# Block reads one chunk earlier, an evenly spaced last batch, and shifted statistics steps in a fused normalise-attend kernel

## The chip, the cores and the metric

One core of one Trainium2 chip runs the whole program. The metric is the device time of one execution in microseconds (us). Engines: TensorE (PE, with its weight loads as PEld), VectorE (DVE), ScalarE (ACT), GpSimd (POOL) and SyncE (SP), which here only issues transfers. The 16 DMA engines serve the transfers of all queues.

## What is computed

The input x has 8 batches of 200 x 288 tokens with 128 channels, float32. Each batch is normalised over 32 groups of 4 channels (mean and variance over all of its 57,600 tokens), and every normalised token attends to 128 fixed patterns:

```
pat_k  = pattern @ Wk.T + bk
qry    = gn(x) @ Wq.T + bq
weight = softmax(pat_k . qry / sqrt(128))     # over the 128 patterns
out    = x + weight @ pattern
```

The output can't start before the statistics of its batch are complete, since they fold into the 128 x 128 matrix that x is multiplied by (M_sb) and the bias (bias_sb).

## The kernel before, in words

**Units.** A batch is 50 chunks of 576 KB (128 partitions x 9 tokens x 128 channels). A chunk is 3 steps, a step is 3 tiles of 128 tokens. So there are 150 steps in a batch and 1200 in all; below, "step k" is counted within its batch. `a` is a chunk's number in its batch, `w` its number over all batches.

**PE, one slot per step (L646 to L654).** In slot s, PE turns x of step s from token-major to channel-major (turn_x, L598, 3 transposes), forms the logits of step s-1 (L618), turns the shifted logits of step s-3 (L626) and mixes the patterns for step s-4 (L633).

**DVE, per step (L523 to L550).** The largest logit of each token (L469), the shift by it (L476), the reciprocal of the sum (L485) for three steps earlier. Into these steps are laid 160 BATCH_NORM_STATS instructions (L423) per batch, on the next batch: five pairs of slabs, 32 groups each, spread evenly from the step STATS_FROM[p] to STATS_FROM[p+1] (STATS_FROM_FIRST in batch 0). ACT takes the turned x from PSUM (L368), exponentiates (L382) and scales (L375). POOL adds x to the result (L353). ACT also issues the stores (L388).

**Turned in blocks.** For some chunks PE does no turn_x. Instead x is read a second time from memory with the 32 x 32 blocks already in their turned places (read_blocks, L290 to L300, four DMAs of 144 KB with runs of 128 bytes), and DVE turns within the blocks (turn_blocks, L494, one STREAM_TRANSPOSE per step). ACT has no copy to make for such a step either. in_blocks (L176) picks the chunks: a % 5 == 3 from chunk 16 on, and in the last batch every even a above 0, 24 chunks. turn_step (L205) says at which step DVE does it: 4i-10 steps after the chunk's first step (i = 0, 1, 2), in the last batch 2i-5. DVE waits for the four DMAs in its first turn of a chunk (L492). Two buffers (raw_sb) take such chunks in batches 0 to 6, four places of the slab area (no longer needed) in the last.

**SP's queue (L302 to L312)** is one list in order. For chunk w: wait until the output of chunk w is stored (L251), refill its place (L268 a slab piece of the next batch, where a < 10; else L248 the x of chunk w + 8), then a slab piece of the next batch (load_ahead, from a = 6 on, L272 to L283; each new slab waits for the statistics of the pair whose place it takes, L242), then the block read of chunk w + READ_LEAD = w + 9 if that chunk is one of the blocks. Whatever SP waits for holds up everything behind it.

```
b, a = divmod(w, CHUNKS)
return w >= BLOCKS_FROM and (a % 2 == 0 and a > 0 if b == B - 1 else a % 5 == 3)
```

The start of the program (the first 98 us) loads batch 0, takes its statistics and forms its matrix; the change does not touch it.

Of the kernel before, what the change touches and what calls it, by code (L numbers as in the profile page):

```python
# [12 lines left out]
GROUP_CHUNK = 3  # L13
CHUNK_T = TILES * GROUP_CHUNK
SLAB_CHUNKS = 5
# [4 lines left out]
CHUNKS = SLABS * SLAB_CHUNKS  # L20
HELD = (SLABS - HELD_FROM) * SLAB_CHUNKS
AGAIN = CHUNKS - HELD
XBUFS = 8
STEPS = CHUNKS * GROUP_CHUNK
# [6 lines left out]

BLOCK = 32
BLOCKS = P // BLOCK
RAWS, LAST_RAWS = 2, 4
READ_LEAD = 9
BLOCKS_FROM = 16


TURNED_AHEAD = HELD * GROUP_CHUNK
STATS_FROM_FIRST = (0, 36, 61, 85, 110, 134)  # L40
RING_READ_LEAD = 3
LOWEST = -3.0e38

# [3 lines left out]
STORE_LAG = 7  # L47
STORES = HELD + XBUFS

STATS_FROM = (0, 29, 55, 81, 108, 134)  # L50
AHEAD_FROM = 6
SUM_AT, MEAN_AT, SQUARES_AT, MOMENTS_AT, SCALE_AT = 137, 139, 142, 144, 147
POOL_VARIANCES_AT, POOL_SQUARES_AT, POOL_RSTD_AT = 133, 136, 141
NORM_PE, NORM_DVE, NORM_POOL = 3, 9, 4
# [2 lines left out]
def program(nc, x, pattern, Wq, bq, Wk, bk, out):  # L57
    B, H, W_, C = x.shape
# [16 lines left out]
    with ExitStack() as ctx:  # L75
        def sb(name, shape, dt=F32):
            return ctx.enter_context(nc.sbuf_tensor(name, shape, dt))

        def sem(name):
            return ctx.enter_context(nc.semaphore(name))  # L80

        slab = sb("slab", [P, SLAB_BUFS, SLAB_CHUNKS, CHUNK_T * C])
        x_sb = sb("x_sb", [P, XBUFS, CHUNK_T * C])
        raw_sb = sb("raw_sb", [P, RAWS, CHUNK_T * C])
# [54 lines left out]
        x_loaded = [sem(f"x_loaded{i}") for i in range(XBUFS)]  # L139
# [18 lines left out]
        def wait_group(eng, done, g):  # L158
            if g >= 0:
                eng.wait_ge(done, g + 1)  # L160

        def input_chunk(a):

            return AGAIN + a if a < HELD else a - HELD
# [11 lines left out]
        def in_blocks(w):  # L176

            b, a = divmod(w, CHUNKS)
            return w >= BLOCKS_FROM and (a % 2 == 0 and a > 0 if b == B - 1 else a % 5 == 3)


        by_blocks = [w for w in range(B * CHUNKS) if in_blocks(w)]
        block_number = {w: n for n, w in enumerate(by_blocks)}
        first_last = sum(w < (B - 1) * CHUNKS for w in by_blocks)
# [7 lines left out]
        def raw_of(n):  # L192

            i = raw_place(n)[0]
            return raw_sb[:, i, :] if i < RAWS else slab[:, 0, i - RAWS, :]

        def raw_reader(n):

# [5 lines left out]

        def turn_step(w, i):  # L205

            return w * GROUP_CHUNK + (2 * i - 5 if w >= (B - 1) * CHUNKS else 4 * i - 10)


        turns = {turn_step(w, i): (w, i) for w in by_blocks for i in range(GROUP_CHUNK)}  # L210
# [23 lines left out]
        @block.sync  # L234
        def _(sp):
            def load_piece(b, j, i):
                buf = j % SLAB_BUFS
                sp.dma_start(slab[:, buf, i, :],  # L238
                             x_chunks[b * CHUNKS + j * SLAB_CHUNKS + i]).then_inc(slab_loaded[buf], 16)

            def wait_pair(b, p):
                sp.wait_ge(pair_used, b * PAIRS + p + 1)  # L242

            def load_again(r):

                b, i = divmod(r, AGAIN)
                if b < B:
                    sp.dma_start(x_sb[:, r % XBUFS, :], x_chunks[b * CHUNKS + i]).then_inc(x_loaded[r % XBUFS], 16)  # L248

            def wait_stored(w):  # L250
                sp.wait_ge(out_stored[w % STORES], (w // STORES + 1) * 16)  # L251

            for j in range(SLABS):
                if j >= SLAB_BUFS:
                    wait_pair(0, (j - SLAB_BUFS) // 2)
                for i in range(SLAB_CHUNKS):
                    load_piece(0, j, i)
            for j in range(HELD_FROM - SLAB_BUFS):
                wait_pair(0, (j + SLAB_BUFS) // 2)
                for i in range(SLAB_CHUNKS):  # L260
                    load_piece(1, j, i)

            def refill(w):

                b, a = divmod(w, CHUNKS)
                if a < HELD:
                    if b + 1 < B:
                        load_piece(b + 1, HELD_FROM - SLAB_BUFS + a // SLAB_CHUNKS, a % SLAB_CHUNKS)  # L268
                else:
                    load_again(b * AGAIN + a - HELD + XBUFS)  # L270

            def load_ahead(b, a):  # L272

                at = a - AHEAD_FROM
                if at < 0 or at >= HELD_FROM * SLAB_CHUNKS:
                    return
                j, i = SLAB_BUFS + at // SLAB_CHUNKS, at % SLAB_CHUNKS
                to = b + 1 + j // SLABS
                if to >= B:
                    return  # L280
                if i == 0:
                    wait_pair(b + 1, (j - SLAB_BUFS) // 2)
                load_piece(to, j % SLABS, i)  # L283

            def load_first(i):

                wait_group(sp, logits_ready, i * GROUP_CHUNK + GROUP_CHUNK - 1)
                load_again(i)

            def read_blocks(w):  # L290

                n = block_number[w]
                wait_group(sp, logits_ready, raw_reader(n) * GROUP_CHUNK + GROUP_CHUNK - 1)
                b, a = divmod(w, CHUNKS)
                blocks = x_chunks[b * CHUNKS + input_chunk(a)].rearrange(
                    "(i p) (t j c) -> j p t i c", i=BLOCKS, j=BLOCKS, c=BLOCK)
                for j in range(BLOCKS):
                    sp.dma_start(  # L298
                        raw_of(n)[j * BLOCK:(j + 1) * BLOCK, :].rearrange("p (t i c) -> p t i c", i=BLOCKS, c=BLOCK),
                        blocks[j]).then_inc(blocks_read[raw_place(n)[0]], 16)  # L300

            for i in range(RING_READ_LEAD):  # L302
                load_first(i)
            for w in range(B * CHUNKS):
                b, a = divmod(w, CHUNKS)
                if w + RING_READ_LEAD < XBUFS:
                    load_first(w + RING_READ_LEAD)
                wait_stored(w)
                refill(w)
                load_ahead(b, a)  # L310
                if w + READ_LEAD in block_number:
                    read_blocks(w + READ_LEAD)  # L312

        @block.gpsimd
        def _(pool):
            pool.memset(part_weight[:, :], 1.0 / half_count).then_inc(pool_const, 1)
            pool.memset(ident[:, :], 0.0).then_inc(pool_const, 1)
            pool.memset(mean_w[:, :], 1.0 / (P * means)).then_inc(pool_const, 1)
            pool.memset(minus_half[:, :], -0.5).then_inc(pool_const, 1)
            pool.wait_ge(pool_const, 4)  # L320
            pool.affine_select(out=ident[:, :], in_=ident[:, :], compare_op=ALU.not_equal, fill=1.0,
                               base=0, pattern=[[-1, P]], channel_multiplier=1).then_inc(pool_const, 1)

            def own_variances(b):
                pool.wait_ge(norm_dve, b * NORM_DVE + 1)
                own = stats[:, :, :, :].rearrange("p g s (h f) -> p g (s h) f", f=3)[:, :, :, 2]
                weight = part_weight[:, :].unsqueeze(2).broadcast_to((P, NG, means))
                pool.tensor_tensor(spread[:, :, :], own, weight, ALU.mult).then_inc(norm_pool, 1)

            def squares(b):  # L330
                pool.wait_ge(norm_dve, b * NORM_DVE + 3)
                pool.tensor_tensor(dev2[:, :, :], dev[:, :, :], dev[:, :, :], ALU.mult).then_inc(norm_pool, 1)
                pool.wait_ge(norm_pool, b * NORM_POOL + 2)
                pool.tensor_tensor(spread[:, :, :], spread[:, :, :], dev2[:, :, :], ALU.add).then_inc(norm_pool, 1)

            def inverse_std(b):
                pool.wait_ge(norm_dve, b * NORM_DVE + 7)
                pool.tensor_tensor(rstd[:, :], var_eps[:, :], minus_half[:, :], ALU.pow).then_inc(norm_pool, 1)

            own_variances(0)  # L340
            squares(0)
            inverse_std(0)
            for g in range(G):
                b, k = divmod(g, STEPS)
                if b + 1 < B:
                    if k == POOL_VARIANCES_AT:
                        own_variances(b + 1)
                    if k == POOL_SQUARES_AT:
                        squares(b + 1)
                    if k == POOL_RSTD_AT:  # L350
                        inverse_std(b + 1)
                wait_group(pool, scaled, g)
                pool.tensor_tensor(group_columns(g), group_columns(g), y_sb[:, g % RING, :],  # L353
                                   ALU.add).then_inc(added, 1)
# [49 lines left out]
        def _(dve):  # L404
# [91 lines left out]
            def stats_due(b, k):  # L496


                begin = STATS_FROM if b else STATS_FROM_FIRST
                if b + 1 >= B or k >= begin[PAIRS]:  # L500
# [180 lines left out]
```

## Time and profile before

| | |
|---|---|
| median of 3 runs | 2452.63 us (2448.41 to 2455.84) |
| the profiled execution's own time | 2451.48 us |
| its span, first to last instruction | 2449.3 us |
| PE busy | 2348.3 us, 96% |
| DVE busy | 2286.1 us, 93% |
| ACT busy | 1947.5 us, 80% |
| POOL busy | 1230.1 us, 50% |
| mean DMA rate | 294 GB/s |
| packets under 512 B | 443,408 of 587,528 |

Busy shares are averages over the span. A row of the groups of instructions gives the count, the busy time, the mean in ns of one, and the idle time of its engine just before it with what ended that idle time. The granted clock is that of PE as a share of full speed.

### The profile page before, as it was taken

How to read it: one execution, taken by the hardware profiler on the slowest of the kernel's cores; microseconds unless marked ns; L12 is line 12 of the kernel's file. 1: busy time of each engine (PE TensorE's matmuls, PEld its weight loads, DVE VectorE, ACT ScalarE, POOL GpSimd, SP SyncE). 2: the span in 40 equal slices, each digit the busy share in tenths (PEclk: the TensorE clock that was granted, in tenths of full speed). 3: DMA queues.
4: the chain of work that ended last, by engine and by line, in shares of the span. 5: the costliest groups of instructions: out<-in, count | busy, mean ns of one | idle time of the engine just before them, and what ended most of it. 6: DMA issues, size and time to landing. Idle time of an engine off the chain costs nothing.

```text
span 2449.3 us, 71044 instructions
## 1 busy us (share of the span) xinstructions
PE 2348.3 (96%) x20853; PEld 2326.5 (95%) x20853; DVE 2286.1 (93%) x11231; ACT 1947.5 (80%) x5728; POOL 1230.1 (50%) x1241
## 2 busy tenths in 40 slices
PE   0699999999999999999999999999999999999998
PEld 0599999999999999999999999999999999999998
DVE  6899999999999999999999999999999999988897
ACT  0487878888888888888888888888788878888887
POOL 0154545555555555555455555555455545555555
PEclk9899999999999999999999999999999999999999
DMA  9789999899979999899997999989999899787995
GB/s 391 291 296 302 333 294 293 252 328 329 328 256 296 320 313 323 250 294 328 323 325 239 315 327 325 300 251 311 321 314 292 264 312 322 230 225 200 272 274 183
DMA packets 587528, 719.10 MB, mean 294 GB/s; under 512 B 443408, under 2 KB 443792, under 8 KB 587152
## 3 DMA queue, kind: packets, MB, share of 16 engines
q1 hardware_dynamic: 528832, 478.42, 66.0%
q10 hardware_dynamic: 58320, 236.15, 24.6%
q8 instruction: 177, 2.90, 0.5%
q14 instruction: 199, 1.63, 0.2%
HBM read 478.54 MB, written 235.93 MB: 292 GB/s over the span
## 4 chain that ended last, share of the span: by engine, by line
PE 90%; DMA 3%; SPq 2%; DVE 2%; issue 1%; ACT 0%; POOL 0%; POOLq 0%; DVEq 0%; ACTq 0%
PE mix_ps L633 32%; PE logit_ps L618 31%; PE turn_ps L626 15%; PE xT_ps L598 11%; SPq L298 2%; DVE stats L423 2%; DMA slab<-in_x_dram 2%; DMA raw_sb<-in_x_dram 1%; SPq L238 0%; DMA out_dram<-x_sb 0%; ACT y_sb L375 0%; DVE shift_sb L476 0%; PE logit_ps L577 0%; ACT prob_sb L382 0%; DVE logit_ps L469 0%
## 5 line engine op out<-in xcount | busy, mean ns | idle before, releaser
L353 POOL TENSOR_TENSOR x_sb<-x_sb,y_sb 128x384 f32<-128x384 f32 x960 | 964.8, 1005 | 877.6 <-ACT y_sb L375 877.6
L375 ACT ACTIVATE y_sb<-mix_ps,rsum 128x128 f32<-128x128 f32 x3600 | 1062.0, 366 | 283.8 <-DVE rsum L485 241.6
L469 DVE CUSTOM_DVE_ANT_0 logit_ps<-logit_ps,bias_sb 128x128 f32<-128x128 f32 x3600 | 939.6, 315 | 82.5 <-PE logit_ps L618 63.7
L633 PE MATMUL mix_ps<-pat_aug,prob_sb 128*128 128x129 f32 x7200 | 1008.0, 276 | 7.4 <-ACT prob_sb L382 3.0
L633 PEld LDWEIGHTS mix_ps<-pat_aug,prob_sb 128*128 128x128 f32 x7200 | 899.2, 192 | 18.4 <-issue 12.4
L618 PE MATMUL logit_ps<-M_sb,xT_sb 128*128 128x128 f32 x5382 | 749.7, 275 | 11.0 <-DVE shift_sb L476 11.0
L618 PEld LDWEIGHTS logit_ps<-M_sb,xT_sb 128*128 128x128 f32 x5382 | 672.8, 192 | 12.2 <-DVE shift_sb L476 12.2
L476 DVE TENSOR_TENSOR shift_sb<-logit_ps,top 128x384 f32<-128x384 f32 x1200 | 643.5, 536 | 18.2 <-DVE top L469 0.9
L423 DVE BATCH_NORM_STATS2 stats<-slab 128x6 f32<-128x360 f32 x1280 | 651.5, 519 | 4.2 <-DMA slab<-in_x_dram 4.2
L382 ACT ACTIVATE prob_sb<-turn_ps 128x384 f32<-128x384 f32 x1200 | 600.6, 500 | 18.2 <-PE turn_ps L626 18.2
L626 PE MATMUL turn_ps<-ident,shift_sb 128*128 128x128 f32 x3600 | 590.4, 273 | 0.0
L368 ACT ACTIVATE xT_sb<-xT_ps 128x384 f32<-128x384 f32 x897 | 443.8, 495 | 122.5 <-PE xT_ps L598 100.7
L469 DVE DVE_READ_ACCUMULATOR2_ANT top<- 128x1 f32 x3600 | 502.0, 139 | 0.0
L626 PEld LDWEIGHTS turn_ps<-ident,shift_sb 128*128 128x128 f32 x3600 | 435.2, 142 | 0.0
L598 PE MATMUL xT_ps<-ident,x_sb 128*128 128x128 f32 x2205 | 361.5, 273 | 0.0
L353 POOL TENSOR_TENSOR slab<-slab,y_sb 128x384 f32<-128x384 f32 x240 | 241.2, 1005 | 226.9 <-ACT y_sb L375 226.9
L598 PEld LDWEIGHTS xT_ps<-ident,x_sb 128*128 128x128 f32 x2205 | 266.2, 142 | 0.0
L485 DVE RECIPROCAL rsum<-mix_ps 128x3 f32<-128x3 f32 x1200 | 201.5, 168 | 3.3 <-PE mix_ps L633 2.3
L618 PE MATMUL logit_ps<-M_sb,raw_sb 128*128 128x128 f32 x1242 | 173.0, 275 | 0.0
L618 PEld LDWEIGHTS logit_ps<-M_sb,raw_sb 128*128 128x128 f32 x1242 | 155.2, 192 | 0.0
L598 PE MATMUL xT_ps<-ident,slab 128*128 128x128 f32 x576 | 97.4, 282 | 54.2 <-DMA slab<-in_x_dram 53.7
L494 DVE STREAM_TRANSPOSE raw_sb<-raw_sb 128x384 f32<-128x384 f32 x201 | 115.1, 573 | 25.5 <-DMA raw_sb<-in_x_dram 25.3
(53 smaller groups left out, 360.6 us busy)
## 6 DMA issues: line engine op xcount, KB each, us to landing
slab<-in_x_dram SPq DMA_DIRECT2D x400, 576.0 KB, 7.5
x_sb<-in_x_dram SPq DMA_DIRECT2D x320, 576.0 KB, 6.0
out_dram<-x_sb ACTq DMA_DIRECT2D x320, 576.0 KB, 5.8
out_dram<-slab ACTq DMA_DIRECT2D x80, 576.0 KB, 4.4
raw_sb<-in_x_dram SPq DMA_DIRECT2D x268, 144.0 KB, 6.3
slab<-in_x_dram SPq DMA_DIRECT2D x96, 144.0 KB, 6.0
Wk_sb<-in_L_conv_Wk_dram ACTq DMA_DIRECT2D x1, 64.0 KB, 4.3
pat_aug<-in_L_conv_pattern_dram ACTq DMA_DIRECT2D x1, 64.0 KB, 5.4
```

The source lines that it names most:

```text
L353: pool.tensor_tensor(group_columns(g), group_columns(g), y_sb[:, g % RING, :], ALU.add).then_inc(added, 1)
L368: act.activation(x_columns(g), xT_ps[:, e % BANKS, 0:TILES * P], ACT.Copy).then_inc(x_cols, 1)
L375: last = act.activation(tile(y_sb, g % RING, t), tile(mix_ps, g % BANKS, t, C, W1), ACT.Copy, scale=rsum[:, g % RING, t:t + 1])
L382: act.activation(prob_sb[:, g % RING, :], turn_ps[:, g % BANKS, 0:TILES * P], ACT.Exp).then_inc(probs, 1)
L423: done = dve.bn_stats(stats[:, group, p, :], view[:, :, :, group, :])
L469: last = dve.tensor_tensor_reduce(own, own, bias_sb[:, :], 1.0, LOWEST, ALU.add, ALU.max, top[:, g % RING, t:t + 1])
L476: dve.tensor_tensor(shift_sb[:, g % RING, :].rearrange("p (t k) -> p t k", t=TILES), logit_ps[:, g % BANKS, 0:TILES * K].rearrange("p (t k ...
L485: dve.reciprocal(rsum[:, g % RING, :], sums).then_inc(recips, 1)
L598: last = pe.transpose(tile(xT_ps, e % BANKS, t), x_now[:, t * C:(t + 1) * C], ident[:, :])
L618: last = pe.matmul(tile(logit_ps, g % BANKS, t), x_columns(g)[:, t * P:(t + 1) * P], M_sb[:, b % 2, :], start=True, stop=True)
L626: last = pe.transpose(tile(turn_ps, g % BANKS, t), tile(shift_sb, g % RING, t), ident[:, :])
L633: last = pe.matmul(tile(mix_ps, g % BANKS, t, W1, W1), tile(prob_sb, g % RING, t), pat_aug[:, :], start=True, stop=True)
```

## The change

- READ_LEAD becomes 10: SP issues the block read of chunk w + 10 after the refills of chunk w.
- In the last batch the chunks with a % 5 in (0, 2, 4), without a = 0, are turned in blocks: 29 chunks, not 24. Their 87 turns are laid at steps 1, 2, 4, 6, 7, 9, 11, 12, 14 of every 15 (three in five steps), 3 to 6 steps before their use. Their buffers are six slab places, not four.
- The statistics of the next batch begin at other steps: pair 1 at step 27 (29), pair 2 at 53 (55), pair 3 at 80 (81), pair 4 at 108 (108); in batch 0 at 33, 58, 83, 109 (36, 61, 85, 110).
- In batch 0, the slab pieces are loaded from a = 7 on, not 6.
- POOL waits, ahead of its first addition to a chunk turned in blocks, until that chunk's x has been loaded.

```diff
-RAWS, LAST_RAWS = 2, 4
-READ_LEAD = 9
+RAWS, LAST_RAWS = 2, 6
+READ_LEAD = 10
+
+LAST_TURNED = (0, 2, 4)
+LAST_GROUPS = len(LAST_TURNED) * GROUP_CHUNK
...
-STATS_FROM_FIRST = (0, 36, 61, 85, 110, 134)
+STATS_FROM_FIRST = (0, 33, 58, 83, 109, 134)
...
-STATS_FROM = (0, 29, 55, 81, 108, 134)
-AHEAD_FROM = 6
+STATS_FROM = (0, 27, 53, 80, 108, 134)
+AHEAD_FROM, AHEAD_FROM_FIRST = 6, 7
...
-            return w >= BLOCKS_FROM and (a % 2 == 0 and a > 0 if b == B - 1 else a % 5 == 3)
+            return w >= BLOCKS_FROM and (a % 5 in LAST_TURNED and a > 0 if b == B - 1 else a % 5 == 3)
...
-            return raw_sb[:, i, :] if i < RAWS else slab[:, 0, i - RAWS, :]
+            return raw_sb[:, i, :] if i < RAWS else slab[:, (i - RAWS) // SLAB_CHUNKS, (i - RAWS) % SLAB_CHUNKS, :]
...
-            return w * GROUP_CHUNK + (2 * i - 5 if w >= (B - 1) * CHUNKS else 4 * i - 10)
+            if w < (B - 1) * CHUNKS:
+                return w * GROUP_CHUNK + 4 * i - 10
+            e = (block_number[w] - first_last) * GROUP_CHUNK + i
+            return (B - 1) * STEPS + 1 + e * 5 * GROUP_CHUNK // LAST_GROUPS
...
-                at = a - AHEAD_FROM
+                at = a - (AHEAD_FROM if b else AHEAD_FROM_FIRST)
...
+                w = g // GROUP_CHUNK
+                if w in block_number and w % CHUNKS >= HELD and g % GROUP_CHUNK == 0:
+
+                    r = b * AGAIN + w % CHUNKS - HELD
+                    pool.wait_ge(x_loaded[r % XBUFS], (r // XBUFS + 1) * 16)
                 wait_group(pool, scaled, g)
```

## Rows read from the trace of the kernel before

**Rows 1.** Busy time by stretch: us, then busy per engine, granted clock, DMA share, GB/s

```profile
400.00:693.00 293.00, 292.33 (x2622) 290.95 (x2621) 281.90 (x1401) 245.23 (x720) 153.56 (x155) 1.00 0.93 303
2243.00:2398.00 155.00, 155.00 (x1398) 155.00 (x1398) 138.84 (x720) 126.20 (x382) 84.99 (x85) 1.00 0.97 267
```

**Rows 2.** Timeline of PE, last batch, first instruction of three slots: start, length

```profile
2302.78 0.49 PE L626 MATMUL turn_ps<-ident,shift_sb 128*128 128x128 f32 x3
2304.78 0.49 PE L626 MATMUL turn_ps<-ident,shift_sb 128*128 128x128 f32 x3
...
2306.44 0.49 PE L626 MATMUL turn_ps<-ident,shift_sb 128*128 128x128 f32 x3
```

**Rows 3.** The groups of instructions: the turning within blocks in batches 0 to 6

```profile
L494 DVE STREAM_TRANSPOSE raw_sb<-raw_sb 128x384 f32<-128x384 f32 x201 | 115.1, 573 | 25.5 <-DMA raw_sb<-in_x_dram 25.3
```

**Rows 4.** Timeline of DVE: the four longest of those waits, in brackets

```profile
186.12 0.58 DVE L494 STREAM_TRANSPOSE raw_sb<-raw_sb 128x384 f32<-128x384 f32 x1 [4.75 <-DMA raw_sb<-in_x_dram]
...
337.76 0.58 DVE L494 STREAM_TRANSPOSE raw_sb<-raw_sb 128x384 f32<-128x384 f32 x1 [4.75 <-DMA raw_sb<-in_x_dram]
...
1721.68 0.58 DVE L494 STREAM_TRANSPOSE raw_sb<-raw_sb 128x384 f32<-128x384 f32 x1 [3.31 <-DMA raw_sb<-in_x_dram]
...
2017.57 0.58 DVE L494 STREAM_TRANSPOSE raw_sb<-raw_sb 128x384 f32<-128x384 f32 x1 [3.12 <-DMA raw_sb<-in_x_dram]
```

**Rows 5.** Who waited for whom, whole span: us in total, times, longest

```profile
PEld logit_ps L618 <- DVE shift_sb L476: 13.0, 6, 3.7
```

**Rows 6.** Timeline of PE around the first two of those waits

```profile
182.32 0.49 PE L626 MATMUL turn_ps<-ident,shift_sb 128*128 128x128 f32 x3
...
194.12 0.49 PE L626 MATMUL turn_ps<-ident,shift_sb 128*128 128x128 f32 x3
...
333.93 0.49 PE L626 MATMUL turn_ps<-ident,shift_sb 128*128 128x128 f32 x3
...
343.26 0.49 PE L626 MATMUL turn_ps<-ident,shift_sb 128*128 128x128 f32 x3
```

**Rows 7.** Busy time by stretch, columns as in rows 1, after the first wait

```profile
188.00:192.00 4.00, 3.72 (x21) 3.52 (x20) 3.02 (x13) 3.33 (x11) 2.00 (x2) 0.62 1.01 408
```

**Rows 8.** SP's own waits between 145 and 168 us

```profile
SPq L238 <- DVE stats L423: 11.9, 1, 11.9
```

**Rows 9.** Timeline of SP: issues ahead of three late block reads

```profile
167.62 14.35 SPq L298 DMA_DIRECT2D raw_sb<-in_x_dram  x4
...
314.05 0.43 SPq L238 DMA_DIRECT2D slab<-in_x_dram  x1
...
325.55 8.10 SPq L298 DMA_DIRECT2D raw_sb<-in_x_dram  x4
...
1999.06 0.65 SPq L238 DMA_DIRECT2D slab<-in_x_dram  x1
...
2003.74 10.97 SPq L298 DMA_DIRECT2D raw_sb<-in_x_dram  x4
```

**Rows 10.** DMA queues between 2243 and 2398 us: packets, MB, share of 16 engines

```profile
q1 hardware_dynamic: 69396, 24.58, 69.7%
q10 hardware_dynamic: 4032, 16.52, 26.8%
```

**Rows 11.** Timeline of SP, last batch: the block read of chunk 30

```profile
2299.36 7.91 SPq L298 DMA_DIRECT2D slab<-in_x_dram  x4
```

**Rows 12.** DMA issues at 2305.2 us, its fourth DMA: size, us from issue to landing

```profile
slab<-in_x_dram SPq DMA_DIRECT2D x1, 144.0 KB, 5.6
```

**Rows 13.** Timeline of DVE: the first turn of chunk 30 (step 85)

```profile
2321.68 0.57 DVE L494 STREAM_TRANSPOSE slab<-slab 128x384 f32<-128x384 f32 x1
```

**Rows 14.** Timeline of SP, batch 6: the refill of chunk 3, a piece of slab 3

```profile
1901.74 0.33 SPq L238 DMA_DIRECT2D slab<-in_x_dram  x1
```

**Rows 15.** Timeline of DVE, batch 6: the statistics of step 27

```profile
1922.27 0.53 DVE L423 BATCH_NORM_STATS2 stats<-slab 128x6 f32<-128x360 f32 x1
```

**Rows 16.** The instructions on the slab tile: from issue to landing, all its transfers

```profile
DMA to landing us min/median/max: 2.7/6.5/18.4
```

## The prediction, made before the changed kernel ran

> **What bounds the kernel now.** I first read busy time by stretch [rows 1]. In batch 1 PE is busy for 292.33 of 293 us, in the middle of the last batch for all of 155, at full granted clock. So PE sets the pace, and a change is worth what it takes off PE's slots or out of PE's waits. But the DMA engines are near their limit too, at a share of 0.93 and 0.97. The second view is PE's timeline [rows 2]: from one turn_ps group to the next it is 2.00 us where the slot has three x transposes, and 1.66 where it has none (chunk turned in blocks); three transposes are 0.33 us. With 120 and 30 such slots a middle batch would take 290 us; batch 1, takes 293 [rows 1]. What lies between is in the third view: who waited for whom.
>
> There DVE waits 25.3 us for block reads in batches 0 to 6, in 17 waits [rows 3], of which four make 15.9 [rows 4]. PE is hit through the shifted logits: 13.0 us of idle time in six waits [rows 5]. Idle is not all that it loses. From 182.32 to 194.12 there are three slots, 6.0 us, done in 11.8; from 333.93 to 343.26 two slots, 4.0 us, in 9.33 [rows 6]. So the two waits of 4.75 us cost 5.8 and 5.3 us. Behind the first the granted clock was 0.62 over 4 us [rows 7], a mix of the two levels 1.2 and 2.4 GHz; there the restart was slow as well as late. In the last batch no turn waits for its read.
>
> **Term 1, the last batch: -5.0 us.** 29 chunks instead of 24 are turned in blocks: 15 slots fall from 2.00 to 1.66. 15 x 0.33 = 5.0 us, all on the path, as long as PE stays the bound. Three things have to cover that.
> DVE: 15 more transposes of 573 ns [rows 3]. Between 2243 and 2398 it is busy 138.84 of 155 us [rows 1]; with a tenth more of the 85 steps (8.5 x 0.573 = 4.9) in a stretch 2.8 us shorter that is 144 of 152, 94%. In batch 1 it is at 281.9 of 293, 96%, and PE hardly waits. Cost nothing; if the cover went, up to the 8.6 us of the transposes.
> ACT loses 15 copies and has room (126 of 155 us).
> DMA: this is the tight one, see term 3.
>
> **Term 2, the late block reads: -17 us.** The read of chunk w+10 now goes out behind the refills of chunk w, one chunk (5.4 to 5.9 us) earlier in SP's order. What does it pass? The wait for the store of the next chunk, one x load and one slab piece, which now stand behind its four DMAs. For the raw buffer it asks that chunk w's logits are done, and chunk w is already stored by then; no new wait. Can it be earlier at each of the four places?
> Wait 2: the read was issued at 325.55, behind the store wait that follows the issue ending at 314.48; it could go out 11.0 us earlier and was 4.75 late [rows 4, 9]. Wait 4: it was issued at 2003.74, the place one chunk ahead was free at 1999.71; 4.0 us for 3.12 [rows 4, 9]. Wait 3 had more room than wait 4. Wait 1 is of another kind: SP stood for 11.9 us until the statistics of pair 0 were done, at step 36 [rows 8], then had eight slab pieces to issue at once, and the four reads took 14.35 us to be accepted [rows 9]. The changed kernel asks for that pair a chunk later and has it ready at step 33, three slots (6 us) sooner. So the jam mostly goes.
> The gain: 13.0 us of idle time [rows 5], and 4.3 more for the first two waits (5.8 + 5.3 lost against 3.4 + 3.4 idle). That is 17.3 us; the lesser waits lose PE a few tenths each. I take 17, since one or two may remain where others are cured. Lower end: 8.5. Upper end: 19.5.
>
> **Term 3, DMA in the last batch: 0 us.** Between 2243 and 2398 us, 28 chunks are stored, 28 loaded and 14 read in blocks at a share of 0.97: 150.4 us of all 16 engines, 26.8 per five chunks [rows 1]. A store costs 26.8% of 155 / 28 = 1.48 us, so, with loads at the same, a block read costs (108.0 - 41.5) / 14 = 4.75 us [rows 10]. Bounds for it: 1.48, as an ordinary load of the same bytes, and 7.7 if the loads cost nothing. The change adds half a block read per five chunks: 26.8 + 2.4 = 29.2 us, in a time in which PE does five chunks in 9 x 1.67 + 6 x 2.00 = 27.0 us. DMA falls behind by 2.2 us per five chunks, and over the 30 chunks for which SP has both kinds of work, by 13 us.
> Against it stands the slack. The read of chunk 30 has its last DMA in issue at about 2305.1, landed 5.6 us later at 2310.7, and is first turned at 2321.68 [rows 11 to 13]: 11.0 us to spare. The new order adds 5.4; a chunk turned 6 steps ahead and not 5 gives back 1.8. 14.6 us remain for 13, so it just holds, and the reads end with chunk 39. I take 0; at 7.7 us per read the deficit is 22 and the loss 7.4.
> The packets behind that price are of 128 bytes. The Trainium skill, DMA: Bandwidth & Descriptors, "Why small descriptors are slow (HBM only)", charges about three cycles of overhead per packet, which for 128 bytes in 32-byte beats is 7 cycles for 4; as an estimate 1.75 times a load, 2.6 us, and 28.1 us per five chunks. The trace's 4.75 us is dearer than that page's count, so the sum goes by the trace; by either it is 0.
>
> **Small edits.** The steps of the statistics: between two starts there are 32 statistics and about 5 turns; the densest stretch before had 37 in 26 steps (29 to 55), the new first one 37 in 27. No cost. The new POOL wait (one per chunk in blocks) stands ahead of one addition; POOL is busy 85 of 155 us [rows 1] and x of a chunk lands before PE would have needed it, at least five steps ahead of POOL. Behind it are only the additions, and ACT's scaling three steps on. No cost; if x came late it would be late for PE's neighbours first.
>
> **Sum.** -5 - 17 - 0 = -22 us. The profiled execution took 2451.5 us, 1.2 below the median; 2429.5 for it, 2431 for the median. Ends: 2426 to 2436.
>
> **Rivals.**
> A, *the bunching moves along*. SP's queue is held by stores that are themselves slowed by the burst of each block read. If the burst moves, the stores it slows move with it, and the read finds the same full queue. For it: 7 to 14 us to get four DMAs accepted [rows 9]. Against it: the turn's own due step does not move. Half the waits stay: 2431 + 8.5 = 2439.
> B, *DMA bounds the last batch*. It decides once a block read costs more than 5.3 us (26.8 + 2.65 - 27.0 = 2.43 per five chunks, times 6 = 14.6). DVE then waits for blocks late in the last batch, and its steps and PE with it. Price: up to 7.4 us, 2438. The rule of the Trainium skill that supports it is in the same page under "Issuing engines are not separate DMA queues": ACT's stores and SP's reads run on the same 16 engines and interleave, so more reads slow the very stores on which SP waits.
> C, *slower: slab 3 comes late*. The read of chunk 13 now stands ahead of the refill of chunk 4, the last piece of slab 3, whose pair is due at step 27. In batch 6 the piece of chunk 3 is out at 1902.1 [rows 14]; statistics of step 27 run at 1922.27 [rows 15]. If the read took the longest issue seen, 14.35 us [rows 9], and the piece then the longest landing, 18.4 [rows 16], it would be there at 1934.8, 12.6 us late, on DVE and so on PE, in six batches. At half of that, 6.3 x 6 = 38 us, less 22: 2468. It decides from 3.7 us late (landing after 1926). Against it: with an issue of 8 us and a landing of 6.5 it is there at 1916.6.
> D, *it does not do what it says*: the waits return in other places, as many as before, and eat term 1. 2452.
>
> **Chances.** Forecast 0.68, A 0.13, B 0.10, C 0.04, D 0.05. The range takes in A and B with their scatter and the forecast's own low end: 2424 to 2445. A measurement here can tell some 0.3%, 7 us, from no change, so below 2445.3 is faster: the forecast, B and most of A, 0.86; D and the rest of A 0.10 for the same; C 0.04.
>
> **What the changed profile should show.** DVE's waits for raw_sb: a few us, not 25.3; none near 186 us. PE idle for the shift: under 3 us, not 13.0. SP's wait for the statistics in batch 0 under 3 us. 897 - 15 = 882 copies to xT_sb and 87 turns on slab. The last batch 5 us shorter, by its 150 slots 63 x 2.00 + 87 x 1.67 = 271 us (78 and 72 of them before, 276). DMA share in its middle 0.98 or more, with the slack of the block reads shrinking from chunk to chunk but not used up. Wrong would be: waits of DVE on slab in the last batch (B), on the statistics' slabs at steps 27 to 30 (C), or raw_sb waits of 10 us and more (A).

## The result and the profile after

The changed kernel takes 2423.19 us (median of 4 runs, 2422.68 to 2423.61) against 2452.8 for the kernel before (2448.41 to 2455.84): a ratio of 0.9881, interval 0.9863 to 0.9898, 29.6 us less. The forecast was 2431, in a range from 2424: right in direction, too small by a quarter, and just outside its range. The profiled execution went from a span of 2449.3 to 2421.8 us, 27.5 less.

The instructions of the turn within blocks, in the profile after (count, duration min/median/max, first and last start):

```profile
L505 DVE STREAM_TRANSPOSE raw_sb<-raw_sb x201: 565/573/577, 182.3 to 2127.3; 128x384 f32<-128x384 f32 x101
L505 DVE STREAM_TRANSPOSE slab<-slab x87: 569/573/577, 2145.1 to 2403.0; 128x384 f32<-128x384 f32 x87
its engine sat idle before it (us, times) until:
who waited for it (us, times):
```

Both lists of waits are empty: of the 25.3 us of [rows 3, 4] nothing is left. The wait of [rows 5], 13.0 us in six times, is down to one of 0.8, at the start of batch 0 (view of who waited for whom):

```profile
PEld logit_ps L629 <- DVE shift_sb L487: 0.8, 1, 0.8
```

Busy time of stretches of the same kind as [rows 1], batch 1 and the middle of the last batch:

```profile
400.00:693.00 293.00, 292.60 (x2629) 291.72 (x2628) 282.42 (x1405) 246.41 (x723) 154.32 (x155) 1.00 0.95 306
2232.00:2388.00 156.00, 156.00 (x1406) 155.95 (x1406) 143.55 (x749) 124.16 (x382) 87.34 (x87) 1.00 1.03 274
```

SP's wait for the statistics in batch 0, 11.9 us before [rows 8], was expected under 3 us; between 145 and 168 us it is

```profile
SPq L244 <- DVE stats L434: 4.1, 1, 4.1
```

PE is still the bound, DVE rose to 92% in the last batch, and the DMA share there to 1.03: full. How near that is to harm is seen in SP's and DVE's timelines, for chunks 22 and 47 of the last batch. SP's four issues, then DVE's first turn:

```profile
2225.35 9.14 SPq L304 DMA_DIRECT2D slab<-in_x_dram  x4
...
2253.07 0.57 DVE L505 STREAM_TRANSPOSE slab<-slab 128x384 f32<-128x384 f32 x1
...
2371.45 7.76 SPq L304 DMA_DIRECT2D slab<-in_x_dram  x4
...
2388.06 0.57 DVE L505 STREAM_TRANSPOSE slab<-slab 128x384 f32<-128x384 f32 x1
```

The landings of their fourth DMAs, from the DMA issues at 2233.8 and at 2377.5 us:

```profile
slab<-in_x_dram SPq DMA_DIRECT2D x1, 144.0 KB, 4.0
...
slab<-in_x_dram SPq DMA_DIRECT2D x1, 144.0 KB, 6.8
```

Chunk 22 is there at 2237.7, 15.4 us before its turn; chunk 47 at 2384.2, 3.9 us before, the least slack of the batch. The lag that term 3 spoke of is real: between these two it is 2.3 us per five chunks (2.2 forecast), though it doesn't grow evenly (chunks 27, 32, 37 and 42 have 10.5, 9.4, 10.0 and 8.1 us). In batches 0 to 6 the block reads are all in time, but some just so: the smallest slack there is 1.5 us (batch 6, chunk 33).

A third saving, which the prediction had left out, is in the view of who waited for whom, in the row of PE's weight loads for the mix. Before:

```profile
PEld mix_ps L633 <- issue: 12.4, 36, 0.4
```

and after:

```profile
PEld mix_ps L644 <- issue: 9.0, 27, 0.4
```

Nine gaps fewer. They can be placed by taking the time from each step's first turn_ps to the next one's. Call a slot fast if it has no x transposes (1.67 us, not 2.00). Behind the three fast slots of a chunk in blocks, a gap of 0.37 us stood 5 times in each of batches 1 to 6 (behind steps 9, 39, 54, 99, 114), and now stands 3 times (39, 54, 114). In batch 0 there were 2 such gaps and now there are 5. So of 32 gaps 23 are left; the row's few others stand elsewhere.

Summed over all 1200 slots, the slots' total fell by 27.6 us: 4.9 in the last batch (273.8 to 269.0), 20.0 at slots with a late read and 3.3 at the gaps of 0.37, less 0.8 at step 2 of batch 0, a loss that comes and goes between runs. These add up to 27.4.

### The profile page after: what moved, and what is told of

Read it like the earlier page. It is cut to its first block, busy times and chain, and to the rows that moved or that the text cites. A ratio compares the mean times of both kernels' runs of the same rounds, so it can differ in the third digit from the quotient of the medians.

```text
span 2421.8 us, 71034 instructions
## 1 busy us (share of the span) xinstructions
PE 2333.7 (96%) x20808; PEld 2317.9 (96%) x20808; DVE 2288.1 (94%) x11246; ACT 1943.3 (80%) x5713; POOL 1229.6 (51%) x1241
## 4 chain that ended last, share of the span: by engine, by line
PE 95%; DVE 2%; DMA 2%; issue 0%; SPq 0%; ACT 0%; POOL 0%; POOLq 0%; DVEq 0%; ACTq 0%
PE mix_ps L644 33%; PE logit_ps L629 33%; PE turn_ps L637 16%; PE xT_ps L609 12%; DVE stats L434 2%; DMA slab<-in_x_dram 2%; SPq L244 0%; PE logit_ps L588 0%; DVE shift_sb L487 0%; ACT y_sb L386 0%; DVE logit_ps L480 0%; PE logit_ps L595 0%; ACT prob_sb L393 0%; PE logit_ps L582 0%; DVE rsum L496 0%
## 5 line engine op out<-in xcount | busy, mean ns | idle before, releaser
L629 PE MATMUL logit_ps<-M_sb,xT_sb 128*128 128x128 f32 x5292 | 735.5, 275 | 0.0
L629 PEld LDWEIGHTS logit_ps<-M_sb,xT_sb 128*128 128x128 f32 x5292 | 660.5, 192 | 0.0
L379 ACT ACTIVATE xT_sb<-xT_ps 128x384 f32<-128x384 f32 x882 | 436.0, 494 | 124.3 <-PE xT_ps L609 102.4
L609 PE MATMUL xT_ps<-ident,x_sb 128*128 128x128 f32 x2169 | 354.9, 273 | 0.0
L609 PEld LDWEIGHTS xT_ps<-ident,x_sb 128*128 128x128 f32 x2169 | 261.2, 141 | 0.0
L609 PEld LDWEIGHTS xT_ps<-ident,slab 128*128 128x128 f32 x567 | 68.1, 144 | 60.8 <-issue 53.9
```

What stands on the lines that cost most here:

```text
L379: act.activation(x_columns(g), xT_ps[:, e % BANKS, 0:TILES * P], ACT.Copy).then_inc(x_cols, 1)
L609: last = pe.transpose(tile(xT_ps, e % BANKS, t), x_now[:, t * C:(t + 1) * C], ident[:, :])
L629: last = pe.matmul(tile(logit_ps, g % BANKS, t), x_columns(g)[:, t * P:(t + 1) * P], M_sb[:, b % 2, :], start=True, stop=True)
```

## Experiments

The experiments were run in three groups of four (in the order below). The kernels of a group share a chip and the runs of the kernel before, whose medians were 2450.2, 2453.8 and 2450.7 us, within 2444 to 2471; the changed kernel's eight runs, on two chips, lie within 2 us. So the kernels that differ from it in one part are read against its 2422.83 us. The second and third group had no run of the changed kernel beside them, so there the comparison is between chips, and the sums by slots are given as a second reading. The time given first for each is the median.

**after_again**, no edit.

> The changed kernel again, beside the next three, as their mark. Its median was 2423.2 us and should be within 1 us of that. Every theory says the same.

2422.83 us, ratio 0.9894 (0.9879 to 0.9909). The mark for what follows.

**lead9**: one part undone.

```diff
-READ_LEAD = 10
+READ_LEAD = 9
```

> Everything of the change but READ_LEAD, which is 9 again. Theory L (the lead cures the late block reads): by PE's slots the late reads lost 20.0 us in the profiled execution before, 5.8 of them at the first wait of batch 0, which the batch-0 edits cure alone; so 10 to 14 us come back, 2433 to 2437, with 8 us or more of DVE waits for raw_sb. Rival S (the earlier statistics unblock SP, and this cures the reads): 2423 to 2426, with no such waits.

2442.87 us (10 runs, 2438.34 to 2455.32), ratio 0.9979 (0.9961 to 0.9996): +20.0 us, more than expected. The waits of DVE and of PE for DVE's shift, and of DVE between 2240 and 2440 us, in the last batch:

```profile
DVE raw_sb L505 <- DMA raw_sb<-in_x_dram: 22.1, 18, 3.5
PEld logit_ps L629 <- DVE shift_sb L487: 12.2, 9, 2.4
...
DVE slab L505 <- DMA slab<-in_x_dram: 3.5, 4, 1.2
```

The first two are back as in [rows 3, 5], in other batches than before (three of over 3 us, in batches 3, 4 and 5). S falls. In this profile the last batch loses by it too: DVE waits for its block reads four times, and by slots the batch is 1.9 us longer; some 18 us more are lost in batches 3 to 6. At the first place of batch 0 nothing waits: the read of chunk 18 lands 2.6 us before its turn, where it had been 4.75 us late [rows 4]. The scatter is back as well: 17 us between its runs, 1.4 in the changed kernel. Where the late reads fall, and how late they are, differs from run to run.

**first_old**: batch 0 undone.

```diff
-STATS_FROM_FIRST = (0, 33, 58, 83, 109, 134)
+STATS_FROM_FIRST = (0, 36, 61, 85, 110, 134)
-AHEAD_FROM, AHEAD_FROM_FIRST = 6, 7
+AHEAD_FROM, AHEAD_FROM_FIRST = 6, 6
```

> Everything of the change but batch 0, whose statistics steps are 36, 61, 85, 110 and whose slab pieces start at a = 6 again. Theory J (SP's wait for pair 0 in batch 0 and the jam behind it made the first late read): the wait of some 12 us is back, the read of chunk 18 is late by some us although it is asked for one chunk earlier, 3 to 6 us come back, 2426 to 2429. Rival (the lead alone would have been enough there): within 1 us of the changed kernel, 2422.5 to 2424.

2422.73 us, ratio 0.9893 (0.9876 to 0.9909): no difference. SP's own wait between 145 and 168 us, and its timeline there:

```profile
SPq L244 <- DVE stats L434: 11.9, 1, 11.9
```

```profile
153.12 14.81 SPq L244 DMA_DIRECT2D slab<-in_x_dram  x6
167.98 11.08 SPq L304 DMA_DIRECT2D raw_sb<-in_x_dram  x4
```

The wait of [rows 8] is back to the tenth, and the issue of the read begins at 168 as in [rows 9]. But it is taken in 11.1 us, not 14.4, and nothing waits for it: it lands 0.4 us before its turn. So J's price is wrong: beside the longer lead, behind two slab pieces fewer, the batch-0 edits bring nothing that can be measured (by slots they even cost 0.9 us, most of it three more gaps of 0.37). J's cause is not refuted. With the batch-0 edits this read has 2.6 us to spare at a lead of 9 (lead9) and 7.0 at 10 (the changed kernel); without them it is 4.75 and 4.0 us late at 9 (the kernel before, before_last) and within 0.5 us of its turn at 10 (here and in before_lead10). SP's wait and the pieces behind it did make it late; either edit alone is enough.

**last_old**: the last batch undone (every even chunk, turns at 2i-5, four buffers).

```diff
-RAWS, LAST_RAWS = 2, 6
+RAWS, LAST_RAWS = 2, 4
...
-            return w >= BLOCKS_FROM and (a % 5 in LAST_TURNED and a > 0 if b == B - 1 else a % 5 == 3)
+            return w >= BLOCKS_FROM and (a % 2 == 0 and a > 0 if b == B - 1 else a % 5 == 3)
...
```

> Everything of the change but the last batch, where every even chunk is turned in blocks at the old steps (24 chunks). Theory (a slot without x transposes is 0.33 us shorter and nothing else changes): +4.9 us, 2428. Rival (DMA or DVE took part of it): +2 to +4 us.

2428.33 us, ratio 0.9917 (0.9902 to 0.9932): +5.5 us; by slots the last batch is 4.9 longer. Term 1 holds.

**stats_old**: the statistics of batches 1 to 6 undone.

```diff
-STATS_FROM = (0, 27, 53, 80, 108, 134)
+STATS_FROM = (0, 29, 55, 81, 108, 134)
```

> Everything of the change but STATS_FROM, which is 0, 29, 55, 81, 108, 134 again in batches 1 to 6. Theory N (PE loses 0.37 us at the first slot with x transposes after a chunk in blocks whenever DVE has a statistic as well as the third turn of that chunk in one step; the old steps do that 5 times a batch, the new ones 3 times): 12 more such losses, +4.4 us, 2427 to 2428. Rival P (the 0.37 us gaps are the fetching of PE's instructions and come where they come): no more of them than in the changed kernel, 2423 to 2424. Rival S (the earlier pair 0 unblocks SP): waits of SP for statistics of 1 to 3 us a batch return, and some DVE waits for raw_sb with them.

2428.08 us, ratio 0.9896 (0.9878 to 0.9913): +5.3 us. The gaps of the mix, and one wait in the last batch:

```profile
PE xT_ps L609 <- DMA x_sb<-in_x_dram: 1.9, 1, 1.9
PEld mix_ps L644 <- issue: 13.2, 38, 0.4
```

The row now has 38 gaps, and in batches 1 to 6 those of 0.37 us stand at the steps where they stood before; each of those batches is 0.5 to 0.8 us longer, 4.0 in all. P falls: with as many instructions on PE they went with the statistics. Besides, in the profiled execution, the slowest of the four, PE waited once for an x load near the end, which cost 3.7 us over two slots. Its last batch is programmed as that of the changed kernel, so the margin there is not always kept. The four runs lie at 2427.0, 2427.1, 2429.05 and 2429.8 us, and the lower two are 4.2 above the changed kernel, as N has it. No DVE wait for raw_sb came back, so S falls again.

**no_stat_at_third**: in the rule that spreads the statistics, the third turn of a chunk counts as two.

```diff
-                turn = [first + at in turns for at in range(span)]
+                turn = [(turns[first + at][1] // 2 + 1 if first + at in turns else 0) for at in range(span)]
```

> The changed kernel with the statistics laid so that a step with the third turn of a chunk has none; the other steps take them, 160 per batch as before. Theory N: the 23 losses of 0.37 us go (5 in batch 0, 3 in each of six batches), -8.5 us, 2414 to 2416. Rival P: nothing changes, 2423 to 2424. Rival (a denser step elsewhere does the same harm): 2420 to 2425, with the gaps at other slots.

2413.42 us, ratio 0.9836 (0.9819 to 0.9852): -9.4 us against the changed kernel, and

```profile
PEld mix_ps L644 <- issue: 1.6, 6, 0.4
```

All 23 gaps of 0.37 us are gone, 8.3 us by slots; the rest of this profile's gain is mostly at the first steps of batch 0, which differ between executions of one kernel. The same moment in both traces shows the way. The changed kernel, batch 1, steps 36 to 38 (DVE's statistic behind the third turn, its next reciprocal, ACT's scaling and exponential, PE's mix):

```profile
463.20 0.49 DVE L434 BATCH_NORM_STATS2 stats<-slab 128x6 f32<-128x360 f32 x1
...
464.59 0.49 PE L637 MATMUL turn_ps<-ident,shift_sb 128*128 128x128 f32 x3
465.21 0.17 DVE L496 RECIPROCAL rsum<-mix_ps 128x3 f32<-128x3 f32 x1
465.48 0.89 ACT L386 ACTIVATE y_sb<-mix_ps,rsum 128x128 f32<-128x128 f32 x3 [0.84 <-DVE rsum L496]
...
466.24 0.50 ACT L393 ACTIVATE prob_sb<-turn_ps 128x384 f32<-128x384 f32 x1
466.26 0.49 PE L637 MATMUL turn_ps<-ident,shift_sb 128*128 128x128 f32 x3
...
466.89 0.91 PE L644 MATMUL mix_ps<-pat_aug,prob_sb 128*128 128x129 f32 x6
```

and without that statistic:

```profile
460.95 0.49 PE L637 MATMUL turn_ps<-ident,shift_sb 128*128 128x128 f32 x3
461.25 0.18 DVE L496 RECIPROCAL rsum<-mix_ps 128x3 f32<-128x3 f32 x1
...
461.52 0.88 ACT L386 ACTIVATE y_sb<-mix_ps,rsum 128x128 f32<-128x128 f32 x3 [0.41 <-DVE rsum L496]
...
462.28 0.50 ACT L393 ACTIVATE prob_sb<-turn_ps 128x384 f32<-128x384 f32 x1
...
462.66 0.49 PE L637 MATMUL turn_ps<-ident,shift_sb 128*128 128x128 f32 x3
...
462.99 0.84 PE L644 MATMUL mix_ps<-pat_aug,prob_sb 128*128 128x129 f32 x6
```

From PE's turn to the reciprocal it is 0.62 us above and 0.30 below; ACT takes scaling and exponential in order, so the exponential ends 0.48 behind PE's next turn above and 0.12 below, and the mix, due 0.33 behind that turn, starts at 0.63 and at 0.33. A fast slot has no slack for one more 0.49 us on DVE. The profile puts the gap down to issue, but the mix waits for ACT's exponential, which ended 0.15 us before it; where the gaps are larger, in the next experiment, the profile names it. That the statistic makes the gap is shown by moving it; the way through reciprocal, scaling and exponential (theory R below) is read from the two timelines.

**stat_at_third**: the opposite (weights 1, 2, 0 for a chunk's three turns).

```diff
-                turn = [first + at in turns for at in range(span)]
+                turn = [((1, 2, 0)[turns[first + at][1]] if first + at in turns else 0) for at in range(span)]
```

> The opposite: the steps with the third turn always have one or two statistics, 9 places in each of batches 1 to 6 and 6 in batch 0 (23 places in the changed kernel). Theory N: 60 losses instead of 23, 37 x 0.37 = +13.7 us, about 2437, more if two statistics cost more than one. Rival P: 2423 to 2424.

2452.42 us, ratio 0.9998 (0.9987 to 1.001): +29.6 us, twice what N gave. In batches 1 to 6 every third-turn step now costs, and where it has two statistics the loss is 0.29 + 0.51 in two slots (1.9 us of the profiled execution are again a late x load in the last batch):

```profile
PEld mix_ps L644 <- ACT y_sb L386: 16.9, 34, 0.8
PE mix_ps L644 <- ACT prob_sb L393: 12.9, 49, 0.6
PEld mix_ps L644 <- issue: 10.9, 29, 0.4
```

The same amount of work on the same engines, moved by some steps, spans 39 us between this kernel and the one before it.

**last_4of5**: more block reads in the last batch.

```diff
-RAWS, LAST_RAWS = 2, 6
+RAWS, LAST_RAWS = 2, 8
-LAST_TURNED = (0, 2, 4)
+LAST_TURNED = (0, 1, 2, 4)
```

> The changed kernel with four of five chunks of the last batch turned in blocks (39 chunks, eight buffers), to find where DMA binds. Theory D0 (DMA has room: a block read costs no time of its own): 30 more slots fall by 0.33 us, -10 us, 2413. Theory D1 (a block read takes 4.75 us of all 16 engines, worked out from the queues' shares before): 26.8 + 1.5 x 4.75 = 33.9 us per five chunks against 26.0 of PE, 7.9 x 6 = 47 us behind less some 15 of slack, +32 - 10 = +22 us, 2445, with DVE waiting for the block reads on slab. In between if the read costs less: 2 us less per read is 18 us less in all.

2449.21 us, ratio 0.9976 (0.9952 to 0.9999): +26.4 us. D0 falls. The waits between 2240 and 2430 us:

```profile
PEld xT_ps L609 <- DMA x_sb<-in_x_dram: 13.5, 4, 4.1
PE xT_ps L609 <- DMA x_sb<-in_x_dram: 12.8, 4, 3.9
PEld logit_ps L629 <- issue: 4.8, 9, 0.6
PE logit_ps L629 <- DVE slab L505: 2.8, 6, 0.5
```

Two losses are in it. The x loads come late for PE, four times: 22.4 us over the slots in question (D1 had 32 and expected DVE to wait; here every block read is in time, and it is the loads behind them that are late). That is more than the 13.5 us of idle time because PE came back slowly: in the stretches behind the four waits, 3.4 or 6.8 us long, the granted clock was 0.50, the lower level (1.2 GHz). One of them, in the columns of [rows 1]:

```profile
2325.00:2328.40 3.40, 3.40 (x18) 3.40 (x17) 1.91 (x9) 1.85 (x5) 1.00 (x1) 0.50 0.96 249
```

And some turns are laid too near their use, 9.4 us by slots, which is this experiment's own making. The second lengthens PE's five chunks from 26.0 to 27.1 us. As a coarse estimate, 22.4 us with the 15 of slack that D1 assumed fit (26.8 + 1.5 R - 27.1) x 6 for R = 4.4 us per block read, near the 4.75 of the prediction.

**before_lead10**: READ_LEAD 10 in the kernel before, nothing else.

> The kernel before with READ_LEAD 10 and nothing else. Going back to 9 in the changed kernel cost 20.0 us. Theory L: the lead alone takes out the late reads of batches 0 to 6, so about -20 us, 2430 to 2434, with no waits of DVE for raw_sb, at the first place in batch 0 too. Rival S (it needs the earlier statistics beside it): -5 to -12 us, with some of those waits left.

2430.93 us, ratio 0.9891 (0.9838 to 0.9944), -19.8 us. L again, from the other side. SP still waits 12.5 us for the statistics in batch 0. One read is late, that of chunk 18, and PE loses nothing by it:

```profile
182.82 0.58 DVE L494 STREAM_TRANSPOSE raw_sb<-raw_sb 128x384 f32<-128x384 f32 x1 [0.51 <-DMA raw_sb<-in_x_dram]
```

The scatter goes with the late reads: 1.6 us between the runs of this kernel, 27 between those of the kernel before.

**before_last**: the new last batch alone, with POOL's wait for x, nine chunks ahead.

> The kernel before with only the new last batch (29 chunks in blocks at the new steps, six buffers, POOL's wait for x), read nine chunks ahead. Theory (15 slots shorter by 0.33 us, DMA room just enough): -5 us against the kernel before, 2446 to 2449. Theory D1 adds that with one chunk less of lead the slack of some 4 us at the end of the batch is gone, so that DVE waits for slab or PE for x_sb late in the last batch: -1 to -4 us.

2448.24 us, ratio 0.9982 (0.9954 to 1.001): not clear of the noise, since the late reads' scatter lies over it (2440.95 to 2458.93). In its profile the last batch is 4.9 us shorter by slots and nothing waits there; DVE's waits for raw_sb are 29.1 us in 19. POOL's new wait shows nowhere. The changed kernel without that wait was not run, so its price rests on this absence alone.

**recip_first**: in third-turn steps the reciprocal ahead of turn and shift.

```diff
+                third = g in turns and turns[g][1] == 2 and g < (B - 1) * STEPS
+                if third:
+                    reciprocal(g - RECIP_LAG)
...
-                if g >= RECIP_LAG:
+                if g >= RECIP_LAG and not third:
                     reciprocal(g - RECIP_LAG)
```

> The changed kernel, but in the 67 steps with the third turn of a chunk (batches 0 to 6) DVE takes the reciprocal before the turn and the shift, not after. Nothing is moved off DVE. Theory R (the 0.37 us are the way DVE's late reciprocal, ACT's scaling, ACT's exponential, PE's mix): the 23 losses go or shrink, -4 to -8 us, 2415 to 2419. Rival (DVE is late with the shift, and PE waits for that): the shift comes later by 0.17 us or more, the losses grow, 2423 to 2427.

2449.06 us, ratio 0.9971 (0.9947 to 0.9994): +26.2 us, against both. Its waits:

```profile
DVE rsum L496 <- PE mix_ps L647: 12.9, 50, 1.5
...
PEld mix_ps L647 <- ACT y_sb L386: 12.2, 25, 0.6
```

At that point the sum it inverts isn't there; DVE stands for PE's mix, and is later with all that follows. It tells nothing for or against R; R rests on the two timelines above.

**dense_start**: no_stat_at_third and four more chunks (1, 6, 11, 16) in blocks in the last batch.

> The kernel without a statistic beside a third turn, and in the last batch chunks 1, 6, 11 and 16 turned in blocks as well (33 in all, eight buffers), where DMA still has room: no x is loaded in the first ten chunks. Against that kernel's 2413.4: if only the later part of the batch is bound by DMA, 12 slots fall by 0.33 us, -4 us, 2409 to 2410. If the 19 us of DMA work that four more block reads are pushes the later ones back past their slack of some 4 us, +5 to +10 us, 2418 to 2423.

Their turns are spaced anew as well (from three steps before the batch on). 2409.84 us, ratio 0.9806 (0.9762 to 0.985): 3.6 us less than no_stat_at_third, and 3.6 by slots. It beats the kernel before by 41 us and the changed one by 13.

## Why the prediction was right and wrong

- **What bounds the kernel**: right. PE's slots and waits account for 27.4 of the 27.5 us between the two profiles.
- **Term 1, -5.0**: right. 4.9 by slots, 5.5 +/- 1 by the runs. DVE, ACT and POOL covered it as said.
- **Term 2, -17**: right in mechanism, too small. The lead is worth 20.0 taken out and 19.8 put in. The working took idle time plus the excess of the first two waits, and gave the other fifteen "a few tenths". By slots the four long waits had cost 16.7 and the rest 3.3, together 20.0 in the very trace that was read. The step of taking off some for "one or two that may remain" had no row behind it either; none remained. The reason given for wait 1, SP's wait for the statistics of batch 0, holds, but the edits made for it were not needed: the lead alone is enough (first_old), as they alone would have been (lead9). SP's wait there came to 4.1 us, not under 3.
- **Term 3, 0**: right in both profiles of the changed kernel, with 3.9 us of slack left in the first against 1.6 worked out. But the margin is thin, and that no run lost by it is in part luck: with the same last batch, stats_old and stat_at_third each lost 3.7 and 1.9 us to one late x load. The price of a block read came out at 4.4 by a coarse fit.
- **"The steps of the statistics ... No cost"**: this is the step that failed. A density over 26 steps says nothing of one step; which step a statistic falls into is worth 0.37 us each time. The new steps took away 12 such losses in batches 1 to 6 and put 3 more into batch 0: 3.3 us net by slots. Undoing them in batches 1 to 6 alone cost 5.3 us by the medians, and 4.0 by slots, where the late x load in the last batch is left out. The row with 36 gaps and 12.4 us was there to be read, and was passed over, as "issue" names no engine.
- The sum: 4.9 + 20 + 3 to 4 is 28 to 29, where the forecast had 22. The range's lower end had no room for a gain from a part costed at nothing. Nor do its ends follow from the terms: 8.5 and 19.5 for term 2 give 2439.5 and 2428.5, where the prediction has 2436 and 2426. Term 2 at its measured 20 would still have given 2428, well inside the range; the 3.3 to 4.0 us of the statistics bring that to 2424, its very edge, and the median fell 0.8 below.
- Rival A did not come, nor C or D. B's mechanism was seen one step further on, in last_4of5, and in small in the late x loads of stats_old and stat_at_third.

## What to carry to other kernels

Measure what a wait costs on the engine that bounds: start to start of its slots, summed, not its idle row; the many small waits belong in it. Where short slots follow each other, look at what each single step puts on the engine next to the bound, and keep the step just ahead of the short slots free. Here late transfers showed as scatter between runs as well as time (between ten or more runs of a kernel, 13 to 27 us with late block reads, 9 with the late x loads of last_4of5, under 4 otherwise), so wide scatter is a reason to look for one.

## What was not expected of the hardware

- The four DMAs of a block read held SP's queue for 7.8 us (chunk 47 of the last batch) or 11.1 us (batch 0 in first_old), and in the changed kernel's profile, at a DMA share of 1.03, everything still arrived in time: DMA could be filled without cost until the slack of its order was used up.
- In last_4of5, with the DMA engines as full, the first to be late was the plain x load that stood behind the block reads (12.8 us of PE's waits), not a block read. In lead9, where each read was asked for one chunk later, it was the block reads of the last batch (3.5 us of DVE's waits).
